# Inner attention: the clamp of the heads' sums of squares on GpSimd instead of VectorE

**Profiler page.** One profiled execution on the slowest core, in us unless ns is written; L12 is line 12 of the kernel. 1 busy time (PEld: TensorE's weight loads), 2 busy tenths in 40 slices (PEclk: granted clock), 3 DMA queues, 4 the chain that ended last, 5 costly groups with the idle time before them and its releaser, 6 DMA issues.

```text
span 1984.2 us, 30875 instructions; the slowest of 8 cores (1963.2 to 1984.2 us)
## 1 busy us (share of the span) xinstructions
PE 1782.9 (90%) x10944; PEld 838.1 (42%) x10944; DVE 950.1 (48%) x1689; ACT 853.3 (43%) x1477; POOL 843.3 (43%) x892
## 2 busy tenths in 40 slices
PE   2799999947778888999999999788888999999998
PEld 1355555523334443444444444334444444444443
DVE  0367777735588883222212212688883222223333
ACT  1477888835568782221111101568782221112211
POOL 2677777746998861110000013998861110001001
PEclk8899999969799998999999999989998999999999
DMA  9833344494486655873025441485555873038713
GB/s 172 200 71 90 86 91 99 91 120 92 79 132 116 121 103 97 136 114 57 1 43 76 66 85 24 68 139 113 126 101 97 136 114 56 22 53 152 150 43 106
DMA packets 360115, 190.45 MB, mean 96 GB/s; under 512 B 285164, under 2 KB 334828, under 8 KB 359968
## 3 DMA queue, kind: packets, MB, share of 16 engines
q0 software_dynamic: 64352, 88.56, 26.9%
q1 hardware_dynamic: 295616, 99.92, 25.1%
HBM read 167.40 MB, written 16.78 MB: 93 GB/s over the span
## 4 chain that ended last, share of the span: by engine, by line
PE 71%; DVE 9%; POOL 9%; DMA 6%; issue 3%; ACT 2%; SPq 0%; POOLq 0%; ACTq 0%; DVEq 0%
PE pX L1023 10%; PE pJ L815 9%; PE pJ L1023 6%; PE pJ L931 5%; PE pJ L1003 4%; PE pJ L1004 4%; PE pS L1003 4%; PE tr L1003 4%; PE pX L1003 4%; PE pX L1004 4%; PE tbf L1004 4%; PE pS L1004 4%; DMA o_pt<-o_p 3%; DVE cols L1328 2%; DMA wkT_bf<-wkT 2%
## 5 line engine op out<-in xcount | busy, mean ns | idle before, releaser
L563 POOL DMA_DIRECT2D w1bf<-w1p x72 | 55.5, 773 | 576.1 <-PE tbf L1004 552.9
L931 PE MATMUL pJ<-i_wqkv,i_xT 128*128 128x512 bf16 x768 | 194.7, 399 | 42.2 <-DVE x_sb L1401 14.4
L1023 PE MATMUL pX<-w2bf,geglu 128*128 128x512 bf16 x880 | 202.9, 384 | 0.0
L1468 DVE SCALAR_TENSOR_TENSOR geglu<-pX,b1a_sb,gelu 128x512 bf16<-128x512 f32 x88 | 62.0, 746 | 243.6 <-PE pX L1004 243.6
L1211 ACT ACTIVATE gelu<-pJ,b1g_sb 128x512 f32<-128x512 f32 x88 | 55.7, 684 | 266.5 <-PE pJ L1004 266.5
L1211 ACT ACTIVATE gelu<-pS,b1g_sb 128x512 f32<-128x512 f32 (+1 forms) x88 | 55.6, 683 | 241.1 <-PE pS L1004 241.1
L1003 PE MATMUL pJ<-ln2T,w1bf 128*128 128x512 bf16 x352 | 135.7, 386 | 4.4 <-DVE x_sb L1401 2.3
L1004 PE MATMUL pJ<-ln2T,w1bf 128*128 128x512 bf16 x352 | 135.5, 385 | 0.0
L1468 DVE SCALAR_TENSOR_TENSOR geglu<-tr,b1a_sb,gelu 128x512 bf16<-128x512 f32 (+1 forms) x44 | 33.0, 750 | 212.7 <-PE tbf L1004 212.7
L1003 PE MATMUL pS<-ln2T,w1bf 128*128 128x512 bf16 (+1 forms) x352 | 133.5, 379 | 0.0
L1003 PE MATMUL pX<-ln2T,w1bf 128*128 128x512 bf16 x352 | 133.4, 379 | 0.0
(11 more groups left out here) (176 smaller groups left out, 3874.0 us busy)
## 6 DMA issues: line engine op xcount, KB each, us to landing
w1bf<-w1p POOLq DMA_DIRECT2D x36, 1024.0 KB, 9.9
w2bf<-w POOLq DMA_DIRECT2D x42, 256.0 KB, 11.1
x_scratch<-x_sb POOLq DMA_DIRECT2D x16, 512.0 KB, 3.6
x1b<-x_scratch SPq DMA_DIRECT2D x16, 512.0 KB, 4.8
out<-x_sb SPq DMA_DIRECT2D x15, 512.0 KB, 2.9
h2B<-x_sb SPq DMA_DIRECT2D x32, 224.0 KB, 2.6
i_wqkv<-wqkv POOLq DMA_DIRECT2D x16, 384.0 KB, 10.6
x_sb<-x POOLq DMA_DIRECT2D x1, 4096.0 KB, 84.9
```

The costliest lines, as they stand in the source:

```text
L563: pool.dma_start(bass.AP(FB[l].w1[n % 2], j * 512, [[4096, 128], [512, nj], [1, gw]]), bass.AP(dram[f"w1p{l}"].tensor, j * 2 * HID * 128 + ...
L931: last = pe.matmul(ps[:], B.xT[e % 2][:, x:x + 128], B.wqkv[:, o:o + INNER], start=(j == 0), stop=(j == 7))
L1023: last = pe.matmul(ps[:, 0:512], B.gg[0:kw, (ii * NHT + kk) * 128:(ii * NHT + kk) * 128 + 128], B.w2[0:kw, kk * D + n * 512:kk * D + n * 5 ...
L1468: dve.scalar_tensor_tensor(out, HB[ht % 2][2 + half][0:ow, :].rearrange("p (t k) -> p t k", t=4), b1a[l][0:ow, ht:ht + 1], B.gl[half][0:ow ...
```

**Old kernel.**

| what | value |
|---|---|
| time, median of 3 runs | 1986.13 us (1984.76 to 1988.62) |
| the profiled execution's own time | 1985.75 us |
| its span, slowest core | 1984.2 us |
| TensorE matmul busy | 1782.9 us (90%) |
| VectorE busy | 950.1 us (48%) |
| ScalarE busy | 853.3 us (43%) |
| GpSimd busy | 843.3 us (43%) |

**Reference program.**

```python
def l2norm(t):
    return t / jnp.clip(jnp.linalg.norm(t, axis=-1, keepdims=True), 1e-12)
...
q, k, v = (to_heads(q), to_heads(k), to_heads(v))
q = l2norm(q) * qs
k = l2norm(k) * ksc
q, k = rotary_xpos(q, k)
o = local_attention(q, k, v)
x = x + o @ wo
```

**Change tried.** The clamp becomes an instruction of GpSimd, in front of the power and waited for by it. VectorE's sum now signals GpSimd itself; before it overwrites the sums it waits until GpSimd has finished the heads of the tile before.

```diff
 def inner_normal(j, e):
     B = IB[e // NT]
-    own.mark(pool.tensor_tensor(i_rn[j], i_ss[j], c_mhalf[:, 0:8], ALU.pow)._wait_ge(iV_ss, 2 * e + j + 1))
+    own.mark(pool.tensor_scalar_max(i_ss[j], i_ss[j], 1.0e-24)._wait_ge(iV_ss, 2 * e + j + 1))
+    own.mark(pool.tensor_tensor(i_rn[j], i_ss[j], c_mhalf[:, 0:8], ALU.pow)._wait_ge(G_self, own.n))
...
 def inner_sums(j, e):
     B = IB[e // NT]
-    own.mark(dve.tensor_reduce(i_ss[j], per_head(B.sq, 8), AX.X, ALU.add)._wait_ge(iA_sq, 2 * e + j + 1))
-    dve.tensor_scalar_max(i_ss[j], i_ss[j], 1.0e-24)._wait_ge(V_self, own.n).then_inc(iV_ss, 1)
+    if e:
+        dve.wait_ge((iG_k, iG_q)[j], e)
+    dve.tensor_reduce(i_ss[j], per_head(B.sq, 8), AX.X, ALU.add)._wait_ge(
+        iA_sq, 2 * e + j + 1).then_inc(iV_ss, 1)
```

**After the run.** Slower: a run takes 1.6% more time than it did.

The change made the kernel slower. Its time is 2019.49 us (median of 4 runs) beside 1985.9 us, a ratio of 1.0157 with a 95% interval of 1.0139 to 1.0175, about +31 us.

The account below looks back on a forecast made before the run. The prediction took waits through VectorE and TensorE to bound the full steps, and GpSimd each block's first five. Its terms, -3 - 5 + 4 = -4 us, gave 1982 us, range 1972 to 1993 us.

Parts of the forecast that it names:

- The change takes 1.3 us of clamps a step off VectorE: Inner attention's full steps: clamps on the VectorE and TensorE wait chain; about 1.0 of 1.3 us reaches TensorE's path.
- Two clamps of 0.3 us each on GpSimd: On GpSimd, two added eight-column instructions, wait between clamp and power included: 0.3 us each, 0.6 us a step.
- The loop spans two steps: From k rotation over q heads' turn to next but one projection; a step changes by half of (0.6 - 1.0), -0.2 us.
- Full steps give -3 us with a layer norm and -5 us without: Full steps of both blocks: 16 with a layer norm on GpSimd give -3 us, 6 without give -5 us.
- The relief of 0.8 us: Full steps without a layer norm, some 3 a block: GpSimd has room, so each gains 0.8 us, 6 x -0.8 = -5 us.
- The first steps cost 4 us: First five steps of a block, GpSimd setting the pace: 10 x 0.6 = 6 us, 4 counted as other engines hide some.
- The strongest way to slower: The power's wait for GpSimd's own clamp bounds all 32 steps: +19 us, 2005 us; slower by over 0.2% had 0.24.

**Why the prediction was wrong.**

The forecast was 1982 us, a little faster; the change measured 2019.49 us, ratio 1.0157. The main cause is a collision that the change brought about: GpSimd's clamp of q makes the q heads 0.45 us later against GpSimd's own rotation, so that VectorE's join, an instruction of two columns, starts 0.05 us after a 1.26 us instruction of GpSimd and waits it out. It takes 1.23 us instead of 0.47, the k sum behind it is late, and GpSimd idles 1.04 us a step. With the one operand of that join moved to PSUM, and nothing else changed, the join took 0.16 us beside the same GpSimd instruction, the step fell from 17.09 to 16.03 us, and the ratio from 1.0157 to 1.0069, so that the collision is some 17 of the 31 us. With the join in PSUM, 5.2 us are left in the first steps and 2.4 in the full steps, where the clamps add their own length, and 6.6 us outside these steps, which were not tied to the change (means of the cores).

The Trainium skill, page "SBUF — State Buffer", section "Who interferes with whom", says that a VectorE instruction with two SBUF inputs contends with a GpSimd instruction that reads SBUF, the later one blocks until the first is done, and one with at most one SBUF input outside the 2-port modes does not contend. The trace agrees: the join took 1.23 us behind GpSimd's 128x512 instruction and 0.16 us in the same place with one operand in PSUM. One case differs, and there the measurement decides: started 0.28 us behind GpSimd's 1.65 us power of eight columns, which also reads SBUF, the join took 0.16 us and did not wait.

Point by point:

- *The change takes 1.3 us of clamps a step off VectorE, about 1.0 us of it on TensorE's path.* This step failed. With no clamp on any engine a step took 15.69 us instead of 15.82 and the time did not move (0.9998). VectorE's clamps did lie on the chain of waits, but a second loop was only 0.13 us shorter: GpSimd from the k rotation to the layer norm's scale, 11.92 us, then ScalarE, which needs that scale and evicts the next k, 3.77 us. The 1.05 us for which GpSimd stood idle ahead of the k rotation was read as room. It was that loop's last leg. Nor were the 1.3 us work: where no 128x512 instruction of GpSimd was in its way, the VectorE clamp took 0.17 us in the kernel before, and the 1.26 us one started 0.03 us behind such an instruction and ended with it.
- *Two clamps of 0.3 us each on GpSimd.* The size was right, 0.33 us each from the clamp's start to the power's. Their places differ. The k clamp lies inside the loop and costs its full length: with it alone moved the step took 16.14 us. The q clamp lies behind the scale, beside ScalarE's leg, and has no such place in the loop, but it made the q heads 0.45 us later against the k rotation; its cost in a full step is the collision: with it alone moved the step took 16.97 us and the ratio was 1.0123, and with the join in PSUM as well 15.89 us and 1.0036.
- *The loop spans two steps, so a step changes by half of (0.6 - 1.0).* This failed too. The q heads of one tile hold up the k clamp and power of the next, by way of TensorE's turn, the join, and the k sum. The chain after the change closes within one step of 17.09 us, so a delay counted whole, not half: with the k clamp alone moved, its 0.33 us made the step 0.32 us longer.
- *Full steps give -3 us with a layer norm and -5 us without.* They gave +11.8 and +3.9 us, the means of the cores over both layers. The relief of 0.8 us in each of the six steps without a layer norm had no row behind it: with no clamp on any engine these six together lost 1.8 us, and with the change, whose GpSimd has two clamps more, they gained 3.9.
- *The first steps cost 4 us, GpSimd setting the pace.* Right in kind, small in size: these ten steps gave +6.3 us, so the 0.6 us of each counted whole and nothing of it was hidden. With k's clamp alone moved they gave 3.4 us, with q's alone 2.9, and with both but the join in PSUM 6.1, so here it is the clamps' own length and not the collision.
- *The strongest way to slower: GpSimd's wait for its own clamp bounds all 32 steps, 2005 us.* The direction was right and the mechanism incomplete. Its +19 us, beside the measured +31, held GpSimd's own added length, but not that VectorE would be held up by GpSimd; and in the full steps only k's clamp lengthened GpSimd's loop. The clue was in the trace before: the 1.26 us clamp and the join of 0.47 us both ended with an instruction of GpSimd, and the prediction took the first one's length as VectorE's work to be saved.

The costs do not add up: k alone makes a step 0.32 us longer, q alone 1.15, both 1.27. (In the times, +0.67%, +1.23% and +1.57%, the difference is within the intervals.) In the wait for the k sum, k's clamp and the collision partly cover each other (1.28 us with q alone, 1.07 with both).

Two things stay open. The kernel before with its join in PSUM was not tried, so what its 0.47 us cost there is not known; of a full step it could be 0.13 us at most, going by the loop of 11.92 + 3.77 us, which does not contain the join. And the start up to the first tile's heads, 465.6 us before and 470.9 after, differs by up to 25 us between cores of one profile; it was not tied to the change.

**What to carry to other kernels.**

Before taking work off the engine that the chain of waits names, look for the next loop: follow an engine's idle time back through the engines that end it, and ask where that began. Here the named chain and the next loop were 0.13 us apart, so relief was worth 0.13 us and each addition to the second loop its full length. Where VectorE and GpSimd work side by side, list the short VectorE instructions with two SBUF inputs and how far each starts ahead of GpSimd's next long one: the join had 0.4 us of room, and a delay of 0.45 us cost more than twice its own size. An operand in PSUM took this one out of the way. Check the one-input ones in the trace too: the clamp of eight columns, with one SBUF input, also waited (1.26 us beside 0.17).

**What the hardware showed that was not expected.**

- The 128x2 minimum on VectorE took 0.16 us when nothing of GpSimd was in its way, 1.23 to 1.25 us when started 0.04 to 0.05 us behind a 128x512 instruction of GpSimd, and 0.16 us in the same place with one operand in PSUM. Over layer 0 its mean was 337 ns before, 506 ns after, and 157 ns with the operand in PSUM. Beside GpSimd's power of eight columns (1.65 us) it took 0.16 us with both operands in SBUF. In some places it waited for two: started 0.67 us behind one 128x512 instruction that was followed at once by another, it took 1.85 us in the kernel before.
- VectorE's clamp of eight columns, with one SBUF operand and a constant, waited in the same way: 0.17 us alone, 1.26 us started 0.03 us behind a 128x512 instruction of GpSimd. Why it waits with one operand was not tested.
- A loop of waits between engines settles to a fixed period: most steps recur to within some 0.03 us on all eight cores, so that a cost of 0.1 us a step is read from one profile, where the times of two kernels differ by less than their intervals.
- On GpSimd the clamp of eight columns took 0.25 us and the power of eight columns 1.66 us, where the power of one column (L573) took 0.56 us.
